# Sending expert tiles in pairs, with rows turned three tiles ahead and the second product two behind

## What was changed

The first product, the turn and the second product keep their order within a tile, with LEAD 3 and LAG 2 in place of 2 and 1. There are four buffers for `hid` and three for the turned rows, in place of two and two; they lie in a tensor of the graph layer that is free by then. GpSimd's program sends tiles u - 2 and u - 1 at each even tile, and nothing at odd ones, in `first_out` (shown) and in `second_out`, which is changed in the same way.

```diff
-        HIDS, XTS = 2, 2
+        HIDS, XTS = 4, 3
...
-        xT = X[:, HIDS:HIDS + 1, :].rearrange("p a (b w) -> p (a b) w", w=W2)
+        xT = X[:, HIDS:XQ, :].rearrange("p a (b w) -> p (a b) w", w=W2)
...
-        LEAD, LAG = 2, 1
+        LEAD, LAG = 3, 2

         def turned_after(i):
-            return {-1: [0, 1]}.get(i, [i + LEAD])
+            return {-1: [0, 1], 0: [2], 1: [LEAD, LEAD + 1]}.get(i, [i + LEAD])

         def normed_after(i):
-            return {-1: [0, 1], 0: [LEAD, LEAD + 1]}.get(i, [i + LEAD + 1])
+            return {-1: [0, 1, 2], 0: [LEAD, LEAD + 1]}.get(i, [i + LEAD + 1])
...
+            BATCH = 2
+
+            def behind(u, i):
+                if i is None:
+                    return range(BATCH, 0, -1) if u % BATCH == 0 else range(0)
+                if i > TILES - BATCH:
+                    return [1]
+                return range(BATCH, 0, -1) if i >= BATCH and i % BATCH == 0 else range(0)
+
             def first_out(n, u, i, on):
-                if on(-1):
-                    done(pool, s_y, n, u, -1)
+                for d in behind(u, i):
+                    done(pool, s_y, n, u, -d)
                     pool.sem_inc(s_turn2, 1)
-                    u = (u - 1) % S
+                    at = (u - d) % S
                     for k in range(2):
                         pool.indirect_dma_start(
                             second_list[:, :],
-                            bass.IndirectOffsetOnAxis(ap=xin[:, u, k, SLOT1:SLOT1 + 1].bitcast(i32), axis=0),
-                            xin[:, u, k, :], None, bounds_check=ROWS - 1, oob_is_err=False
-                        ).then_inc(s_z[u], 16)
+                            bass.IndirectOffsetOnAxis(ap=xin[:, at, k, SLOT1:SLOT1 + 1].bitcast(i32), axis=0),
+                            xin[:, at, k, :], None, bounds_check=ROWS - 1, oob_is_err=False
+                        ).then_inc(s_z[at], 16)
...
```

More of the change, by code:

```diff
@@ L616, in second_out @@
                             out_rows[:, :],
-                            bass.IndirectOffsetOnAxis(ap=xin[:, u, k, DEST:DEST + 1].bitcast(i32), axis=0),
-                            xin[:, u, k, 0:D], None, bounds_check=TOKENS - 1, oob_is_err=False
-                        ).then_inc(s_z[u], 16)
+                            bass.IndirectOffsetOnAxis(ap=xin[:, at, k, DEST:DEST + 1].bitcast(i32), axis=0),
+                            xin[:, at, k, 0:D], None, bounds_check=TOKENS - 1, oob_is_err=False
+                        ).then_inc(s_z[at], 16)
             tiles(pool, first_out, 0, 1)
```

## What the kernel has to compute

```python
x = x + gnn(layernorm(x), adj, a0, a1, a2, a3)       # attention over neighbours, 4 kinds of edge
# the experts, on y = layernorm(x):
probs = softmax(y @ gate_w + gate_b)                 # 16 experts
top_probs, top_idx = top_k(probs, 2)                 # two per token, made to sum to 1
h1 = y @ w1[e]; h2 = y @ w2[e]                       # 128 -> 256
expert_out = (silu(h1) * h2) @ w3[e]                 # 256 -> 128
x = x + sum over the two experts of gate * expert_out
```

## The kernel as it stood

| what | value |
|---|---|
| time, median of 3 runs | 759.85 us (758.67 to 760.44) |
| the profiled execution: its time, its span | 759.75 us, 758.0 us |
| TensorE (PE) busy | 693.0 us (91%) |
| GpSimd (POOL) busy | 519.4 us (69%) |
| VectorE (DVE), ScalarE (ACT) busy | 503.4 us (66%), 424.4 us (56%) |
| TensorE busy in the windows 380 to 460, 560 to 640 and 640 to 735 us | 80.00 of 80, 80.00 of 80, 95.00 of 95 us |
| TensorE's waits for a DMA from 350 us on | 1.6 us, once |
| granted clock, mean | 0.972 |

### One profiled run, no edit

The page is one execution under the profiler, slowest core; times in us unless marked ns, Lnnn a source line. Parts: engine busy times, 40 slices in busy tenths (PEclk is TensorE's granted clock), DMA queues, the critical chain, the costliest instruction groups (busy, mean ns, idle before and its releaser), DMA issues.

```text
span 758.0 us, 17722 instructions
## 1 busy us (share of the span) xinstructions
PE 693.0 (91%) x4422; PEld 565.0 (75%) x4423; DVE 503.4 (66%) x1706; ACT 424.4 (56%) x1011; POOL 519.4 (69%) x670
## 2 busy tenths in 40 slices
PE   4789999999999997699999999999899999999991
PEld 2355555555665555579999999999799999999991
DVE  2789999999999999766566565565344444444441
ACT  7999999999999994033333333333233333333330
POOL 4235877777788877677777776667567666666663
PEclk9999999999999999589999999999999999999996
DMA  5233444442222211287999877783998777777820
GB/s 166 75 101 113 127 126 138 141 136 90 89 89 86 88 43 33 77 258 201 289 306 301 289 244 241 225 265 112 283 279 247 247 231 236 240 234 245 249 91 0
DMA packets 127460, 133.26 MB, mean 176 GB/s; under 512 B 16362, under 2 KB 98545, under 8 KB 127378
## 3 DMA queue, kind: packets, MB, share of 16 engines
q1 hardware_dynamic: 107008, 94.66, 41.8%
q0 software_dynamic: 15616, 34.38, 13.3%
q10 hardware_dynamic: 4754, 3.25, 1.4%
HBM read 52.28 MB, written 41.19 MB: 123 GB/s over the span
## 4 chain that ended last, share of the span: by engine, by line
PE 43%; ACT 28%; issue 14%; POOL 10%; DVE 2%; DMA 1%; POOLq 0%; SPq 0%; ACTq 0%; DVEq 0%
PE psS L1158 22%; PE bank L1181 11%; ACT late L653 9%; POOL out_dram L615 8%; ACT h L685 7%; ACT late L661 6%; ACT late L643 4%; PE bank L1171 3%; PE bank L1059 3%; POOL second_list L603 2%; PE psS L1046 2%; ACT hT L651 1%; PE bank L1106 1%; ACT x1T L679 1%; PE bank L1075 1%
## 5 line engine op out<-in xcount | busy, mean ns | idle before, releaser
L1158 PE MATMUL psS<-X,late 128*128 128x256 f32 (+1 forms) x1280 | 247.0, 340 | 0.0
L992 DVE TENSOR_TENSOR X<-silu,psS 128x512 f32<-128x512 f32 x144 | 99.1, 688 | 171.2 <-PE psS L1158 166.3
L1158 PEld LDWEIGHTS psS<-X,late 128*128 128x128 f32 x1280 | 200.5, 193 | 16.0 <-ACT X L701 0.4
L696 ACT ACTIVATE silu<-psS 128x512 f32<-128x512 f32 x144 | 86.0, 597 | 199.5 <-PE psS L1158 193.9
L615 POOL DMA_INDIRECT out_dram<-xin x144 | 141.5, 982 | 68.5 <-issue 61.0
L603 POOL DMA_INDIRECT second_list<-xin x144 | 143.1, 994 | 53.3 <-issue 49.4
L591 POOL DMA_INDIRECT first_list<-stage,slot x128 | 129.9, 1015 | 50.5 <-issue 38.0
L1181 PE MATMUL bank<-wts,X 128*128 (+1 forms) x1152 | 152.4, 275 | 0.7 <-issue 0.7
L1181 PEld LDWEIGHTS bank<-wts,X 128*128 128x128 f32 x1152 | 140.0, 192 | 1.1 <-issue 1.1
L1046 PE MATMUL psS<-late,hT 128*128 128x512 f32 x256 | 118.9, 607 | 2.8 <-ACT late L653 2.8
L1007 DVE SCALAR_TENSOR_TENSOR xin<-bank,xin 128x128 f32<-128x128 f32 x288 | 87.4, 345 | 28.8 <-PE bank L1181 25.9
(11 more groups left out here) (156 smaller groups left out, 818.5 us busy)
## 6 DMA issues: line engine op xcount, KB each, us to landing
late<-wts SPq DMA_DIRECT2D x160, 256.0 KB, 3.3
xin<-second_list SPq DMA_DIRECT2D x48, 262.0 KB
X<-in_x_dram SPq DMA_DIRECT2D x32, 256.0 KB, 2.8
late<-in_adj_dram SPq DMA_DIRECT2D x32, 256.0 KB, 3.6
xin<-first_list SPq DMA_DIRECT2D x48, 134.0 KB
xin<-second_list SPq DMA_DIRECT2D x48, 131.0 KB
wts<-in_L_ffn_w_dram SPq DMA_DIRECT2D x48, 128.0 KB
xin<-first_list SPq DMA_DIRECT2D x48, 67.0 KB
```

The source lines that it names most:

```text
L992: v.tensor_tensor(hid[:, u % HIDS, :], silu[:, u % 2, :], psU[u % 2], ALU.mult).then_inc(s_hid[u % TURNS], 1)
L1158: last = mm(out[:, c * W2 + rows.start:c * W2 + rows.stop], at[:, half * H + c * P:half * H + (c + 1) * P], xT[:, u % XTS, rows], start=Tr ...
```

## Expected

The prediction took TensorE as the limit in the steady stretch, unchanged at 2.84 us a tile; 2.8 us between rounds plus 2.6 us at the end made 5.4 us, added to 759.85 for 765.3 us, between 760.5 and 769.

## Timing with the edit

New time over old: 1.0077, so slower.

The changed kernel takes 766.25 us (median of 10 runs, 764.03 to 766.85) against 760.14 us before on the same chips (758.46 to 761.48). The ratio is 1.0077, with a 95% interval of 1.0065 to 1.0090: 6.1 us slower. The profiled execution took 766.37 us, with a span of 764.6 us, 6.6 us longer than before.

The account below looks back on a forecast made before the run.

Parts of the forecast that it names:

- The steady stretch stays at 2.84 us a tile: Steady stretch, TensorE: same matmuls per tile and no wait to remove, so 2.84 us a tile as before.
- The pairs are nearly nothing: GpSimd's batch of two sends: only the place in the program changes, not instruction order; nearly nothing.
- The end costs 2.6 us: End of round two: result 69 ready when 70 was, one more tile of sends behind it, about 2.6 us more.
- The gap between the rounds grows by 2.84 us: Between rounds: the last real send comes one tile, 2.84 us, later and lengthens TensorE's gap by about that.
- Late loads may add something, as slots are held longer: Where loads come late: each ring slot is held longer, so something may be added; no size given.
- The strongest counter-case, small stalls hidden inside a tile: Inside tiles: longer distances remove 0.05 us in each of 144 tiles, 7.2 us, giving 758.0 us; chance of faster 0.11.

## Looking back

### Why the prediction was right, and where a term was off

The main cause of the 6.1 us by which the kernel got slower is the second product two tiles behind: each round ends with its last results later, and GpSimd sends them one after the other. With this lag alone the kernel took 764.55 us against 759.76 us. With this lag alone, but shortened to one again from tile 50 of each round, it took 760.54 us against 760.28 us. So no loss shows on the way, and all of it lies where a round drains. The rest of the 6.1 us comes from turning the rows three tiles ahead. The prediction of 765.3 us said the first of these, and three of its four steps held.

- *The steady stretch stays at 2.84 us a tile.* Right. TensorE is busy throughout, and after the change a tile still takes 2.84 us, or 2.90 us in the later stretch. The longer distances removed no wait there, as there was none.
- *The pairs are nearly nothing.* Right. GpSimd has the same sends in the same order, and waits for the same results. With the pairs alone the kernel took 760.54 us against 759.76 us, a ratio of 1.0011 whose interval (0.9998 to 1.0024) includes 1.
- *The end costs 2.6 us.* Right: from the last tile's first product to the last send it took 10.82 us in place of 8.23. Result 69 came as far behind that first product as result 70 did before (3.50 us), and GpSimd needs 2.57 us for a tile's two sends, so one tile more stands in its queue. With the lag as the only change, the same 2.6 us appeared.
- *The gap between the rounds grows by 2.84 us.* Right for the gap, too large as a price. With the lag as the only change, the last real send of round one came 2.80 us later behind its own tile's first product (10.38 in place of 7.58 us), and the gap from the last first product of one round to the first of the next grew from 6.69 to 9.43 us. But counted from the round's start that send came only 1.7 us later. The term was mis-sized because the sum took the longer gap and did not take off the work that had moved into it: one second product fewer (0.9 us) stands ahead of the first products, and the round's second tile came 0.2 us sooner.
- *Late loads may add something, as slots are held longer*, which the prediction left out of its sum. This was the missing term. With rows turned three tiles ahead as the only change, the kernel took 762.59 us against 759.76 us, 2.8 us slower. In the changed kernel the send of round one's last real tile came 205.39 - 201.22 = 4.2 us later, of which the lag explains 1.7; the remaining 2.5 us lie with the turns. They gained 1.9 us at the start of round one and lost 4.1 us at one stall. The chain of waits shows the turn of tile 13 waiting for a load whose slot GpSimd had freed late, as it was still sending the graph layer's last rows until 341 us. GpSimd was as late before; but before, TensorE asked for that tile only at 358.47, and after at 352.91 (the end of tile 10's first product, when the wait began). So slots held longer were not the reason: the steady stretch lost nothing. The rows were asked for too early in the round's first tiles. That the lead costs this is shown by the run; that it is the slot is read from the chain, and no run changed the number of slots.

So the sum of 5.4 us came near the 6.1 us measured partly by luck, as two errors stood against each other: about 1.1 us too much for the gap, and nothing for the lead. With both put right the sum is 5.4 - 1.1 + 2.5 = 6.8 us; tile 0 started 0.3 us earlier, and the profiled executions lie 6.6 us apart. The strongest counter-case, small stalls hidden inside a tile, did not occur.

### What to carry to other kernels

Where a stage is limited by one engine that is already busy throughout, deeper distances between its steps earned nothing per tile here, and were paid at each drain and each start: count the stages, and price each end by the engine that works off the last results. If the distance is wanted, shorten it again well before the drain; doing so at tile 66 of 72 gave less than 1 us of the 6.1 us back here, as the engine behind needed 2.57 us of each 2.90 us and could not work off the burst in time, while at tile 50 it gave the whole price of the lag back. And before asking for data earlier, look at when its buffer comes free in the first tiles of the stage, not in the steady stretch.

### What the runs showed of the hardware

A short wait of TensorE cost more than itself. In the changed kernel it waited 1.98 us behind tile 10, and the eight matmuls of the next first product then took 3.28 us, not 1.89; the granted clock over 352 to 364 us was 0.86, against 1.00 before. The engine stood still from 352.91 to 354.89; the clock was 1.00 over 352 to 356 us, then 0.50, the lower of its two levels (1.2 GHz), over 356 to 359 us, and 1.00 again over 360 to 364 us. In the two other kernels with rows turned three ahead and the second product two behind, the same turn waited 2.24 and 2.36 us, and the clock was 0.50 over 357 to 359 us in both. From tile 10's first product to tile 12's (351.02 to 360.83) it took 9.8 us where two tiles take 5.7, so the wait of 2 us cost about 4.

With rows turned three ahead as the only change, two waits of 1.01 and 0.98 us did not bring the clock down: it was 1.00 all through 352 to 364 us, and the first product behind them took the usual 1.89 us. Still they stretched their tiles from 2.84 to 4.3 us each (355.39 to 359.72 to 364.01). Of the 0.5 us beyond the first wait, 0.3 us lie between the turn's start and the next first product, 1.42 us (358.30 to 359.72) in place of 1.11 before (358.47 to 359.58).

One indirect DMA of 128 rows kept GpSimd busy for 0.98 to 1.07 us, with 0.30 us to the next where nothing held it back: a tile's two sends took 2.57 to 2.58 us back to back, to the second list (1,048 bytes a row) as to the output (512 bytes). This, and not the time until a send lands, sets how fast the queue at a round's end is worked off.
